# A run of 24 products of zeros ahead of the first expert tile

**Trace summary.** One profiled execution on the slowest core, in us unless ns is written; L12 is line 12 of the kernel. 1 busy time (PEld: TensorE's weight loads), 2 busy tenths in 40 slices (PEclk: granted clock), 3 DMA queues, 4 the chain that ended last, 5 costly groups with the idle time before them and its releaser, 6 DMA issues.

```text
span 962.1 us, 20982 instructions
## 1 busy us (share of the span) xinstructions
PE 821.1 (85%) x6327; PEld 640.8 (67%) x6327; DVE 661.8 (69%) x2048; ACT 538.5 (56%) x1376; POOL 584.0 (61%) x768
## 2 busy tenths in 40 slices
PE   5987999999999999888778877588999999999820
PEld 4766777777777777655455554356888878777710
DVE  6747777877888787887677775664555566666653
ACT  2424667666676667475455545422666666666610
POOL 3686665776566883102656556773599365555576
PEclk9986999999999999998798889856999999999975
DMA  6200212222222220563555866745767699999853
GB/s 159 61 24 16 74 47 58 84 81 60 80 85 58 63 55 2 132 153 94 166 165 167 263 220 208 252 150 138 229 205 209 208 292 288 282 283 284 270 166 113
DMA packets 134667, 143.00 MB, mean 149 GB/s; under 512 B 31763, under 2 KB 120406, under 8 KB 134558
## 3 DMA queue, kind: packets, MB, share of 16 engines
q1 hardware_dynamic: 122270, 108.11, 38.0%
q0 software_dynamic: 12288, 33.57, 11.4%
HBM read 78.54 MB, written 62.93 MB: 147 GB/s over the span
## 4 chain that ended last, share of the span: by engine, by line
PE 69%; DVE 21%; issue 4%; POOL 2%; DMA 2%; ACT 1%; SPq 0%; POOLq 0%; DVEq 0%; ACTq 0%
PE bank L2237 9%; PE bank L2252 9%; PE bank L2229 5%; PE bank L1582 4%; DVE xmax L1490 4%; PE bank L730 3%; PE bank L732 3%; PE bank L682 3%; PE bank L759 3%; PE bank L1557 3%; PE bank L1480 2%; PE bank L2244 2%; PE bank L671 2%; PE bank L763 2%; PE bank L389 1%
## 5 line engine op out<-in xcount | busy, mean ns | idle before, releaser
L1827 POOL DMA_INDIRECT xs<-xrow,slot_idx x128 | 123.9, 968 | 65.1 <-issue 34.7
L920 ACT ACTIVATE probs<-bank 128x512 f32<-128x512 f32 x192 | 113.9, 604 | 85.3 <-PE bank L732 48.2
L2308 DVE TENSOR_TENSOR hid_s<-gate_s,bank 128x128 f32<-128x128 f32 x192 | 55.1, 287 | 102.7 <-ACT gate_s L2283 102.6
L2237 PE MATMUL bank<-up_res,x_turned 128*128 (+1 forms) x768 | 118.8, 278 | 0.1
L2252 PE MATMUL bank<-down_res,hid_t 128*128 (+1 forms) x384 | 116.4, 385 | 0.0
L1665 ACT ACTIVATE probs<-bank 128x512 f32<-128x512 f32 x128 | 75.7, 611 | 67.7 <-PE bank L1557 67.3
L1490 DVE TENSOR_REDUCE xmax<-bank 128x2 f32<-128x512 f32 x128 | 85.2, 686 | 35.8 <-PE bank L1480 35.5
L2237 PEld LDWEIGHTS bank<-up_res,x_turned 128*128 128x128 f32 x768 | 102.3, 194 | 0.6 <-ACT x_turned L2277 0.5
L1480 PE MATMUL bank<-keys_x,query_x 112*128 112x256 f32 x256 | 58.8, 317 | 33.3 <-DVE xmax L1490 33.3
L730 PE MATMUL bank<-query,keys 128*128 128x256 f32 x256 | 82.7, 347 | 0.5 <-ACT probs L920 0.4
L2277 ACT COPY x_turned<-bank 128x256 f32<-128x256 f32 x192 | 72.4, 377 | 18.9 <-PE bank L2229 18.4
(11 more groups left out here) (364 smaller groups left out, 2286.3 us busy)
## 6 DMA issues: line engine op xcount, KB each, us to landing
ys<-y_tile SPq DMA_DIRECT2D x64, 256.0 KB
xs<-zero_b SPq DMA_DIRECT2D x16, 512.0 KB, 3.2
ys<-xn SPq DMA_DIRECT2D x32, 256.0 KB
up_res<-in_w_up SPq DMA_DIRECT2D x6, 1280.0 KB
keys_x<-key_rows_x SPq DMA_DIRECT2D x32, 192.0 KB
ctx_in<-in_ctx SPq DMA_DIRECT2D x32, 128.0 KB, 2.4
key_rows_x<-ctx_hi SPq DMA_DIRECT2D x256, 16.0 KB, 1.5
query_x<-xq_rows_hi SPq DMA_DIRECT2D x64, 64.0 KB
```

The lines of the kernel that those rows point to most:

```text
L920: nc.scalar.activation(probs[:, u, :], SCORE[u % 2][:], ACT.Exp, scale=SCALE)\
L1827: nc.gpsimd.indirect_dma_start(out=xs, out_offset=bass.IndirectOffsetOnAxis(ap=slot_idx[:, r, k:k + 1], axis=0), in_=xrow[r % XROW_RING][: ...
L2237: last = nc.tensor.matmul(bank[2 + j % 2][:, 0:128], x_turned[j % 2][:, c * 128:c * 128 + 128], w[:, 256 * c:256 * c + 192].rearrange("p ( ...
```

**Timings so far.**

- time, median of 3 runs: 965.69 us (962.7 to 966.38)
- the profiled execution's own time: 964.2 us
- its span: 962.1 us
- TensorE busy (PE): 821.1 us, 85%
- VectorE, GpSimd, ScalarE busy: 661.8, 584.0, 538.5 us
- chain that ended last: PE 69%, DVE 21%, issue 4%, rest 6%
- TensorE's granted clock, mean of the run: 0.92
- granted clock from 630 to 660 us: 0.50
- last tile product to the end of the span: about 918 to 962.1 us

**Reference program.**

```python
shared_out = silu(x @ shared_gate_w) * (x @ shared_up_w) @ shared_down_w
probs = softmax(x @ gate_w)                    # 64 experts
topk_w, topk_idx = top_k(probs, 8); topk_w /= topk_w.sum(-1)
for each expert e:                             # gate and up 256 x 64, down 64 x 256
    out += combine[:, e] * ((silu(x @ gw[e]) * (x @ uw[e])) @ dw[e])
out += sigmoid(x @ shared_expert_gate_w) * shared_out
```

**Change tried.** Between odd_spread and the tile loop TensorE computes 24 products of a 128 x 128 bf16 block of zeros with a 128 x 512 bf16 block of zeros. They write bank 0, which the first tile's turn overwrites afterwards. Both blocks of zeros exist already. No wait and no signal is added.

```diff
             pe.wait_ge(S("sharedT_kept"), ended("sharedT_kept") + 4)
             pe.wait_ge(S("shared_added"), ended("shared_added") + B // 2)
             odd_spread(pe)
+            for n in range(24):
+                nc.tensor.matmul(bank[0][:, 0:512], zero_b[:], zero_b4[:], start=True, stop=True)
             pe.wait_ge(S("slots_ready"), ended("slots_ready") + B)
             pe.wait_ge(S("ld_up_res"), ended("ld_up_res") + 16 * 7)
             pe.wait_ge(S("ld_down_res"), ended("ld_down_res") + 16 * 8)
```

**Forecast.** The prediction took TensorE to bound the kernel where the change acts: products of 8.1 or 6.6 us less 2.4 us given back, 5.7 or 4.2, about 5 us net, reaching the end; 970.7 us, range 967.3 to 974.2.

**Outcome.** Run time went up by 0.69%.

The kernel takes 970.91 us (median of 10 runs, 968.99 to 972.45). The kernel before, over 10 runs, takes 964.99 us. The medians differ by 5.92 us. The ratio on record is 1.0069, which is 6.7 us, with a 95% interval of 1.005 to 1.0088, that is 4.8 to 8.5 us slower; it and the difference of the medians are two estimates of one thing, and both lie in the interval.

The account below looks back on a forecast made before the run.

Parts of the forecast that it names:

- TensorE bounds this stretch: Where the products are added, everything waits for TensorE, which works 9.09 of the 10 us from 660 to 670.
- The price of the products: 24 products ahead of the tiles, nothing overlapping: 8.1 us with a late clock rise, 6.6 us with an earlier one.
- the clock rises as late as before: At the added products: 14 run low and 10 high, 8.1 us; less 2.4 given back, net 5.7 us.
- The forecast's own row: Fifteen bf16 products of 64 columns took 0.98 us at the low clock, 1.0 ns a column with all overheads.
- What comes back: First four tile steps, 662.18 to 668.16, run at the high clock: 5.98 us becomes 3.6, a gain of 2.4 us.
- Nothing behind absorbs it: After the tiles, gathers wait for late tiles' stores and combining follows the tile count, so the shift reaches the end.
- the denser work raises it some 3 us in: At the added products: 7 run low and 17 high, 6.6 us; less 2.4 given back, net 4.2 us.
- A rise almost at once: Rival at the products: 5.1 us of products less about 4 us, start-up waits hidden; 966.8 us, no measurable change.
- Zeros that do not count as work for the clock: Rival at the products: zeros do not count as work for the clock; cost about 10.3 us, 976 us.

**Why the prediction was right, and which step of it was not sound.**

The main cause of the 5.92 us: 24 products stand in TensorE's queue with nothing beside them, on the path that sets the end, and cost 8.14 us in the profiled execution; the first tiles, which now run at 2.4 GHz, give 2.28 us back.

**The size, and what luck had in it.** The forecast was 970.7 us, 5.0 us over a kernel before of 965.69 us (three runs). Measured are 970.91 and 964.99 us (ten runs each). The difference was forecast 0.9 us too small and the start 0.7 us too high, so that the time came out within 0.2 us is luck; that it is slower by 4.8 to 8.5 us is what the forecast is to be held against, and its 5.0 lies at the low end.

**TensorE bounds this stretch, and the products are paid in full.** Foretold, and so. TensorE had waited 0.83 us at most ahead of odd_spread and nothing between it and the first tile. With twelve products alone the first turn came 5.10 us later, with 48 it came 11.69 or 13.23 us later.

**The price of the products.** The forecast was 0.43 us each at 1.2 GHz and 0.21 at 2.4 GHz, 8.1 us if the clock rises as late as before and 6.6 if it rises 3 us in. Measured: 8.14 us in the execution of the first comparison, with the clock rising 5.99 us in, and 7.23 us in a second execution of the same kernel, with the rise 4.15 us in. The forecast's own row, 15 short products at 1.0 ns a column with all overheads, would have made it about 0.5 us each at the low clock; the column per cycle that it took in its place is what the runs bear out. The Trainium skill (TensorE: Matmul & The Clock Gate, "Wait — 56ns, not 53.3ns?") gives 426.7 ns from start to start for 512 columns at the low clock and 215.7 ns at the high one. The traces agree: twelve at the low clock took 5.09 us, 424 ns each, and in one execution of 48 products the rise 2.71 us in leaves 41.6 products for the 8.98 us after it, 216 ns each.

**What comes back.** The forecast was 2.4 us, from 5.98 to about 3.6; it is 2.28 us, 5.98 to 3.70. It is the clock and not the head start. When the first tile was held back 6.4 us with TensorE idle, its first steps, at 1.2 GHz, took 2.23 and 1.49 us, against 2.22 and 1.50 in the kernel before. With 48 products the first four steps took 3.71 us, so twice as many gave nothing more back.

**Nothing behind absorbs it.** The forecast had the delay reach the end one for one. In seven executions with delays of 0 to 11 us the rest of the kernel, from the fifth tile's turn on, took 291.5 to 294.9 us with no trend (a spread in which a microsecond could hide), and TensorE's waits ahead of the tiles' turns summed to 8.3 to 11.5 us, with no steady fall. Twice as many products took 975.36 us, 9.1 us over before (interval 7.6 to 11.6), where its traces have 9.42 and 10.96 at the fifth turn. The one comparison that fits less well is twelve products: 3.08 us by the trace, 2.03 by the medians, with an interval of about 0 to 3.0.

**The step that was not sound** is one of two cases that the forecast averaged. In the first the clock rises as late as before, 8.1 - 2.4 = 5.7 us. In the second the denser work raises it some 3 us in, 6.6 - 2.4 = 4.2 us, and this one is not sound. It took a clock that rises early in the kernel after and late in the kernel before. No row showed that denser work raises it sooner, and the traces do not show it either: the moment came 2.7 to 6.0 us after the work began, 2.71 and 5.83 us for one and the same kernel. If it comes early in both, the products are cheaper and there is also less to give back: in the kernel whose first tile was held back with TensorE idle, the tiles met the rise after 4.59 us and took 5.35 us for the first four steps, against 5.98 with the rise at 5.90 and 3.70 with none. At 4.59 us the products would be 10 or 11 at the low clock, about 7.4 us, less 5.35 - 3.70 = 1.65, about 5.8 us; with the rise at 5.99 it is 5.86 us. These are estimates from traces of several kernels. They put the difference near 5.8 us wherever between 4.6 and 6.0 us the rise comes, in place of the forecast's middle of 5.0; the interval of 4.8 to 8.5 us holds both and does not decide between them. The Trainium skill (same page, "What's actually happening") says that the low clock is the default, which activity releases, and that the hardware "doesn't count instructions", with a number of slow products that differs from run to run. The traces agree: with 48 products, 5.83 us at the low clock (13.7 products of 424 ns) in one execution and 2.71 us (6.4 products) in another. That activity releases the clock they bear out in part: with TensorE idle for 6.32 us ahead of the first tile the clock was still low, and it rose 4.59 us into the tiles; but from 630 to 640 us of the kernel before TensorE counts as busy for all 10.00 us at a granted clock of 0.50.

**The rivals.** A rise almost at once (966.8 us) did not occur in any of the traces; the earliest was 2.71 us after the first product. The 4 us that this rival had given back did not show either: the first four steps never took less than 3.70 us, a gain of 2.28. Zeros that do not count as work for the clock (976 us) are refuted: in all four traces with 24 or 48 products the clock rose while nothing but zeros went through TensorE, at most 6.7 us after odd_spread began, and with TensorE idle in their place it rose only 11.7 us after.

**What to carry to other kernels.**

Products that only raise TensorE's clock cost, where its work is ready, their own time, here 8.1 us, against what the low clock cost the work behind them, here 2.3 us. Before adding them, look whether the engine has idle time there that they could fill (not tried here), and bound the gain by the steps that ran at the low clock less the same steps at the high one. The moment of the rise shifts by microseconds from execution to execution, so one trace does not give it, and in a difference of two kernels it should be taken alike for both.

**What the runs showed of the hardware.**

The moment of the rise spread from 2.71 to 5.99 us after the first product or tile, for the same kernel too (2.71 and 5.83 us with 48 products). In four of the traces it rose with nothing but zeros going through TensorE. And a busy TensorE did not raise the clock everywhere. The windows of the kernel before, from 630 to 650 us:

```profile
630.00:640.00 10.00, 10.00 (x53) 7.35 (x52) 5.09 (x20) 5.29 (x10) 7.56 (x9) 0.50 0.29 105
640.00:650.00 10.00, 8.21 (x29) 4.66 (x27) 8.70 (x44) 0.00 (x0) 7.84 (x9) 0.50 0.28 100
```

TensorE counts as busy for 10.00 of 10 us there, for about 7 us in f32 products of 64 rows (L2112), and the granted clock stays at 0.50; what makes this work differ from the tiles, which saw the rise, was not tried.
